# The low matmuls of a granule run behind the high matmuls of the next one

## What was changed

The function that issued a granule's six high and then its six low matmuls is split in two. At each granule TensorE now issues the high matmuls of this granule and then the low matmuls of the one before it in the order of work; after the very last granule its own low matmuls follow at once. Early transposes of the last block step move back by one granule.

```diff
-            def granule(kind, i, q):
+            def high_matmuls(kind, i, q):
                 if q == 0:
 
                     if (kind, i) in EARLY_USER:
...
                 key = kind, i, q
                 s = slot_of(*key)
-
-                last_q = q == LAST[kind]
                 tiles = tiles_of(kind, q)
                 halves = acc[acc_of(kind, i)]
                 pe.wait_ge(zh_done, Z[key])
...
                         pe.matmul(halves[:, e, 0:2 * UNITS], zh[0:k_high, s, u, e * P:(e + 1) * P],
                                   weights[0:k_high, w, :], start=(q == 0 and u == 0), stop=False)
+
+            def low_matmuls(kind, i, q):
+                key = kind, i, q
+                s = slot_of(*key)
+                last_q = q == LAST[kind]
+                tiles = tiles_of(kind, q)
+                halves = acc[acc_of(kind, i)]
                 if key in LOWP:
                     pe.wait_ge(low_pool, LOWP[key])
                 else:
...
                     if exists(kind, i):
-                        granule(kind, i, q)
-                    if (i, o) == (BLOCKS, max(DVE_LOW)):
+                        high_matmuls(kind, i, q)
+                        n0 = Z[kind, i, q]
+                        if n0 > 1:
+                            low_matmuls(*Z_KEYS[n0 - 2])
+                        if n0 == N_GRANULES:
+                            low_matmuls(kind, i, q)
+                    if (i, o) == (BLOCKS, max(DVE_LOW) + 1):
 
                         pe.wait_ge(pooled_done, PHASE["C", BLOCKS - 1])
                         for k in range(4):
```

## What the kernel has to compute

```python
e = jnp.stack([tbl_f[ids[:, f]] for f in range(39)], axis=1)        # B x 39 x 32
def _L0_rec_ref(x, W0, W1, W2, b0, b1, b2):
    hidden, finals = x, []
    for i in range(3):                                              # Ws[i]: (39 * fields) x 200
        z = jnp.einsum('bmd,bnd->bmnd', x, hidden).reshape(B, -1, D)
        cur = jnp.einsum('bcd,co->bod', z, Ws[i]) + bs[i][None, :, None]
        cur = jax.nn.relu(cur)
        if i != 2:
            hidden, direct = cur[:, :100, :], cur[:, 100:, :]
        else:
            direct = cur
        finals.append(direct)
    return jnp.sum(jnp.concatenate(finals, axis=1), axis=-1)        # B x 400
h = jnp.concatenate([_L0_rec_ref(e, ...), dense_ctx], axis=1)
h = jnp.maximum(h @ W_top1 + b_top1, 0.0)
h = jnp.maximum(h @ W_top2 + b_top2, 0.0)
y = h @ W_top3
```

## Baseline

| | before |
|---|---|
| median of 3 runs, us (lowest to highest) | 2702.36 (2701.58 to 2702.97) |
| the profiled execution's own time, us | 2702.96 |
| its span in the trace, us | 2701.2 |
| TensorE matmuls busy, us (share of the span) | 2627.7 (97%) |
| TensorE weight loads busy, us | 2605.8 (96%) |
| GpSimd busy, us | 2155.9 (80%) |
| VectorE busy, us | 1967.4 (73%) |
| ScalarE busy, us | 1533.3 (57%) |
| TensorE's share of the chain that ended last | 94% |

### Its profile

The page is one execution under the profiler, slowest core; times in us unless marked ns, Lnnn a source line. Parts: engine busy times, 40 slices in busy tenths (PEclk is TensorE's granted clock), DMA queues, the critical chain, the costliest instruction groups (busy, mean ns, idle before and its releaser), DMA issues.

```text
span 2701.2 us, 50353 instructions
## 1 busy us (share of the span) xinstructions
PE 2627.7 (97%) x17756; PEld 2605.8 (96%) x17756; DVE 1967.4 (73%) x2729; ACT 1533.3 (57%) x2288; POOL 2155.9 (80%) x1376
## 2 busy tenths in 40 slices
PE   1899999999999999999999999999999999999999
PEld 1799999999999999999999999999999999999997
DVE  3577777778777777778777677777777777777774
ACT  4555555555555555555555555555555555555553
POOL 5778888878888888877888888887877877877772
PEclk9999999999999999999999999999999999999999
DMA  4544444445444444445444444444544434434340
GB/s 152 147 137 130 114 129 129 112 131 140 113 129 126 116 125 127 118 120 142 118 126 126 118 125 126 122 120 127 136 118 125 124 116 125 126 114 127 105 121 26
DMA packets 331216, 331.39 MB, mean 123 GB/s; under 512 B 197180, under 2 KB 223025, under 8 KB 330855
## 3 DMA queue, kind: packets, MB, share of 16 engines
q1 hardware_dynamic: 186643, 308.80, 38.1%
q10 hardware_dynamic: 139328, 16.81, 4.0%
q0 software_dynamic: 4992, 2.57, 0.7%
HBM read 307.07 MB, written 20.97 MB: 121 GB/s over the span
## 4 chain that ended last, share of the span: by engine, by line
PE 94%; POOL 3%; issue 2%; DMA 1%; SPq 0%; ACTq 0%; DVE 0%; ACT 0%; POOLq 0%; DVEq 0%
PE acc_A L854 27%; PE acc_C L854 26%; PE acc_A L862 16%; PE acc_C L862 15%; PE acc_B L854 6%; PE acc_B L862 3%; POOL z_low L500 2%; POOL x_gathered L484 1%; DMA hidden_repeated<-x_transposed_dram 0%; PE x_spread L875 0%; PE acc_B L904 0%; PE acc_A L875 0%; ACTq L543 0%; DMA x_gathered<-tbl,idx 0%; SPq L351 0%
## 5 line engine op out<-in xcount | busy, mean ns | idle before, releaser
L500 POOL TENSOR_TENSOR z_low<-z_full,z_high 128x768 fp32r<-128x768 f32 (+3 forms) x1216 | 2006.6, 1673 | 483.9 <-ACT z_high L553 452.7
L553 ACT ACTIVATE z_high<-z_full 128x768 fp32r<-128x768 f32 (+3 forms) x1216 | 929.1, 775 | 438.2 <-PE acc_C L862 140.5
L749 DVE TENSOR_TENSOR z_full<-x_spread,hidden_repeated 128x768 f32<-128x768 f32 x896 | 823.4, 949 | 201.4 <-issue 198.7
L854 PE MATMUL acc_A<-weights,z_high 128*128 128x400 f32 x4030 | 861.1, 347 | 1.3 <-ACT z_high L553 0.9
L854 PE MATMUL acc_C<-weights,z_high 128*128 128x400 f32 (+1 forms) x3934 | 841.7, 347 | 5.6 <-ACT z_high L553 5.5
L854 PEld LDWEIGHTS acc_A<-weights,z_high 128*128 128x128 f32 x4030 | 689.2, 190 | 1.8 <-ACT z_high L553 1.3
L854 PEld LDWEIGHTS acc_C<-weights,z_high 128*128 128x128 f32 (+1 forms) x3934 | 673.3, 190 | 6.0 <-ACT z_high L553 3.6
L862 PEld LDWEIGHTS acc_A<-weights,z_low 128*128 128x128 f32 x4030 | 552.6, 191 | 5.3 <-POOL z_low L500 3.0
L862 PE MATMUL acc_A<-weights,z_low 128*128 128x200 f32 x4030 | 554.1, 271 | 1.6 <-POOL z_low L500 1.5
L862 PEld LDWEIGHTS acc_C<-weights,z_low 128*128 128x128 f32 (+1 forms) x3934 | 541.9, 191 | 2.3 <-POOL z_low L500 2.0
L862 PE MATMUL acc_C<-weights,z_low 128*128 128x200 f32 (+1 forms) x3934 | 541.1, 272 | 1.0 <-POOL z_low L500 1.0
(11 more groups left out here) (81 smaller groups left out, 587.2 us busy)
## 6 DMA issues: line engine op xcount, KB each, us to landing
hidden_repeated<-hidden_dram_B SPq DMA_DIRECT2D x320, 240.0 KB
hidden_repeated<-hidden_dram_A SPq DMA_DIRECT2D x320, 240.0 KB
x_shifted<-x_transposed_dram SPq DMA_DIRECT2D x61, 819.0 KB
x_repeated<-x_transposed_dram SPq DMA_DIRECT2D x128, 360.0 KB
hidden_dram_A<-hidden_transposed ACTq DMA_DIRECT2D x256, 32.0 KB
hidden_dram_B<-hidden_transposed ACTq DMA_DIRECT2D x252, 32.0 KB
x_repeated<-x_transposed_dram SPq DMA_DIRECT2D x128, 60.0 KB
x_three_times<-x_transposed_dram SPq DMA_DIRECT2D x62, 117.0 KB
```

The lines of the kernel that those rows point to most:

```text
L500: pool.tensor_tensor(zl[0:k, s, 0:n, :], full_of(*key)[0:k, 0:n, :], zh[0:k, s, 0:n, :].bitcast(f32), ALU.subtract).then_inc(low_pool, 1)
L553: act.activation(zh[0:k, s, 0:n, :], full_of(*key)[0:k, 0:n, :], ACT.Copy).then_inc(zh_done, 1)
L749: dve.tensor_tensor(full_of(*key), xps[:, 0:J, :], hr[:, k % HR_SLOTS, q % 2, :].unsqueeze(1).to_broadcast([P, J, COLS]), ALU.mult).then_i ...
L854: pe.matmul(halves[:, e, 0:2 * UNITS], zh[0:k_high, s, u, e * P:(e + 1) * P], weights[0:k_high, w, :], start=(q == 0 and u == 0), stop=False)
```

## Expected

TensorE was taken to bound the kernel from about 180 us to the last block. One high run gained at the start (1.11 us), less small ScalarE waits, summed to about -1 us: 2701 us, range 2694 to 2709 us.

## On the chip

The edit hardly moved the run time (+0.38%).

The kernel became slower: 2712.61 us in the median of six runs (2712.05 to 2713.36), against 2702.47 us (six runs) before. The ratio is 1.0038, with a 95% interval of 1.0027 to 1.0049. That is 10.1 us more, and 2712.61 us lies above the predicted range of 2694 to 2709 us.

What follows compares the result with a forecast made beforehand.

Steps and rivals of the forecast that it cites:

- TensorE bounds the kernel: From about 180 us to the last block: TensorE is the limit, busy 700.00 of 700 us between 1000 and 1700 us.
- no wait would arise in the middle: Middle of the kernel: a granule's high and low runs keep their 1.76 us, as the other engines' room should do.
- The room of the other engines: From a slot's release to its next high matmuls: 7.0 us instead of 8.8 us, enough for ScalarE's copy of under a microsecond.
- The price named for the other side: At one change of kind per block, high parts 0.88 us late: 64 blocks cost 56 us, time 2758 us; slower 0.15.
- high and low runs (a granule's six 400-column and its six 200-column matmuls) still alternate: TensorE's matmul order: each run still follows one of the other kind, so no change in the 1.76 us per granule.
- only the start can gain or lose: Start of the kernel: the only place that can gain, with TensorE idle 9.96 us of 67.5 to 135 us; sum about -1 us.
- The gain of about 1 us at the start: Waits for GpSimd filled by one high run, 1.11 us, less 0.25 to 0.65 us each where low matmuls wait for ScalarE.

Runs made afterwards that it cites:

- run 108: Not a follow-up run's label: in the trace a low run, six 200-column matmuls, takes 108 ns per matmul, 0.65 us by six.

## Review

### Why the prediction was wrong

The change cost 10.1 us (2702.47 to 2712.61 us). Two causes of about the same size make it up. First, each of the 60 full block steps (25 granules: 3 of layer 0, 11 of layer 1, 11 of layer 2) became 0.087 us longer on TensorE itself (40.447 to 40.533 us), 5.2 us in all, because other matmuls now follow each other where one layer gives way to the next. Second, in the last block TensorE waited for products that came too late, 5.2 us in the profiled execution. With the old order put back in that last part alone the kernel took 6.2 us more than before in place of 10.1, which would make this part 3.9 us; the two figures come from two series of runs and are each known to about 3 us.

- That TensorE bounds the kernel, and that no wait would arise in the middle, was right. Over 700 us it stays busy for 700.00 us in both kernels. The room of the other engines, which shrank from 8.8 to 7.0 us by the prediction's account, was enough: with slots given back one high run later and the old order, a block step took 40.447 us, as before. The price named for the other side, 56 us from high parts that come too late at a change of layer in each block, did not occur.

- The step that failed first was that high and low runs (a granule's six 400-column and its six 200-column matmuls) still alternate and so take what they took. In the middle of a layer that held: a granule takes 1.76 us before and after. Around the changes of layer it did not. The spacing of matmuls there depends on which weight tiles they and their neighbours read and on how many rows they contract, and the shift by one granule makes other neighbours. With all runs equally long the new order cost 0.100 us a step; with one weight tile for all 0.040 us; with one tile and 117 rows for all 0.000 us, both orders at 44.000 us. So the step's growth is shown to come from which matmuls follow each other, not from the shift as such, nor from slots, accumulators or waits. Against that even pace of 44.000 us the old order, with the kernel's own tiles and runs equally long, was 0.047 us faster, and the new one 0.053 us slower: the old order had happened to be a good one. How the 0.087 us of the kernel itself, which has short runs too, split between tiles and rows was not measured. What makes a pair of tiles slow, their place or their content, stays open.

- The Trainium skill, "TensorE: Matmul & The Clock Gate", section "Back-to-back issue gap", gives the spacing of a single isolated matmul as a function of its columns, and says that in a stream of weight loads and matmuls both set it. An estimate by its formula for the isolated one is 169 ns at 400 columns and 86 ns at 200. In the trace a high run takes 185 ns per 400-column matmul (1.11 us by six), and a low run 108 ns per 200-column one (0.65 us by six). Both are longer, which fits the second part but does not prove that the weight loads are the reason. A function of the columns alone would have both orders alike, as the prediction did, and the measured steps of 43.953 and 44.053 us decide against it.

- The second step that failed was that only the start can gain or lose. The end was not looked at. Layer 2 of a block needs the hidden rows that its layer 1 sends through DRAM. In the middle the granules of the other layers lie between the two and hide that way. In the last step only layer 2 of block 63 is left, right behind layer 2 of block 62, and before the change it just fitted: TensorE waited 0.21 us in all. Now it waited 1.75 and 1.97 us, and behind these waits its granted clock was at half over 3.4 us, which cost 1.66 us more.

- The 1.97 us are the order's own. When layer 2 of block 62 is done, ScalarE copies its accumulator, VectorE adds and pools it, and behind that in VectorE's order stands a product that TensorE needs. This chain takes 4.10 us from block 62's last low matmuls to the high run that waits, before and after. The new order asks for that high run one low run (0.65 us) earlier and issues the last low matmuls one high run (1.11 us) later, so TensorE has 1.76 us less work in between: 0.21 + 1.76 = 1.97 us. With only the release made 1.11 us later, in the old order, the wait was 1.32 us, which is 0.21 + 1.11, and the kernel took 4.6 us more in all; with the old order put back in the last steps it was the 0.21 us of before.

- The 1.75 us are in part open. In all four traces with the new order kept to the end the hidden rows took 9.5 to 9.8 us from the issue of their store to the first product made of them, in the seven others 7.5 to 8.6 us; in the change itself the store was 1.5 us late, in the three others, with runs made equally long and first waits of 1.14 to 1.27 us, the loads. Whether the new order makes them late was not tested.

- The gain of about 1 us at the start, one high run of 1.11 us less a small loss, did not appear: at the eighth block step the profiled execution was 0.5 us late, about what the steps up to there add up to. The start varies more than that. With runs equally long the new order stood there from 0.03 us early to 2.3 us late against the old one, one execution each, so a gain of 1 us could not be told in a single trace.

### What to carry to other kernels

Where TensorE is full, a reorder that keeps every matmul need not be free: measure the time of one period of the loop from one start to the same start many periods on, to a nanosecond, and compare it between orders, since a busy share of 100% hides a change of 0.2%. Look at the last period by itself: work that hides a chain of evacuation, store, load and product in the middle is missing there. Count the work that the engine has between an accumulator's last matmul and the product queued behind its evacuation (copy, add and pool); here the 1.76 us taken out of it came back as 1.76 us of wait. Such a wait may be paid a second time when a lower granted clock follows it, 1.66 us here.

### What the runs showed of the hardware

- The spacing of matmuls at full granted clock is repeatable to some 3 ns, but depends on their neighbours: in the kernels before and after, high runs of six matmuls took from 1.097 to 1.134 us by their place in the step, and each place kept its time to 3 ns over 50 steps. With one weight tile and one row count, every high run took 1.110 us and every low run 0.650 us.
- Fewer rows alone do not change the pace: all at 117 rows ran at 1.760 us a granule, as those of 128 rows did with one weight tile. A mixture does: with one weight tile and the new order, the two high runs of 128 rows behind low runs of 117 rows took 1.117 and 1.128 us. The Trainium skill, "TensorE: Matmul & The Clock Gate", section "LDWEIGHTS (loading the stationary operand)", says that a weight load's time goes by its columns and not by its rows. The trace of the change agrees (190 ns in the mean for 128 rows, 191 ns for 117, both of 128 columns), and the mixture of matmuls is not covered by it.
- TensorE's granted clock fell from full (2.4 GHz) to half (1.2 GHz) for 3.4 us in the last block in all four traces with the shift kept to the end, each time behind a wait of 1.96 or 1.97 us that followed one of 1.14 to 1.75 us; in the seven other traces, with waits of 0.21 to 1.32 us there, it did not fall in the last block.
